# Two DRAM sums instead of three, fourteen row buffers, and accumulating scatters that trail their tile in a mixture-of-experts kernel

## What was changed

There are two DRAM sums in place of three, and all scatters alternate between them. The separate read-back of a third sum and the VectorE addition `add_two` fall away, and TensorE adds both sums; the result rows are written over the buffer of the first sum in place of the second. The row buffers `xg` go from nine to fourteen. The scatter of tile i waits until tile i+3 has been weighed for the tiles 0 to 19, i+2 for 20 to 25, i+1 for 26 to 31, and tile i itself from 32 on.

```diff
-XG, XT, AR, YR, SUMS, LATE = 9, 2, 3, 6, 3, 3
+XG, XT, AR, YR, SUMS, LATE = 14, 2, 3, 6, 2, 3
...
-        sum_c = sb("sum_c", [P, TILES, M])
+        result = sum_a
...
-        TWO = LAST - 5
-        HOME = [i % SUMS if i < TWO else (TWO + (i - TWO) % 2) % SUMS for i in range(LAST)]
+        HOME = [i % SUMS for i in range(LAST)]
+
+        BEHIND = [3 if i < 20 else 2 if i < 26 else 1 if i < 32 else 0 for i in range(LAST)]
...
-            sp.wait_ge(dma_sum[HOME[TWO - 1]], added(TWO - 1))
-            for u in range(2):
-                sp.dma_start(sum_a[:, 4 * u:4 * u + 4, :], sum_rows[HOME[TWO - 1]][:, 4 * u:4 * u + 4, :]).then_inc(dma_first[u], 16)
-            for i, to, signal in ((LAST - 2, sum_b, dma_second), (LAST - 1, sum_c, dma_third)):
+            for i, to, signal in ((LAST - 2, sum_a, dma_first), (LAST - 1, sum_b, dma_second)):
...
             def add_rows(i):
 
-                pool.wait_ge(act_y, i + 1)
+                pool.wait_ge(act_y, i + 1 + BEHIND[i])
                 if i >= SUMS:
                     pool.wait_ge(dma_sum[HOME[i]], added(i) - 16)
                 pool.indirect_dma_start(out=sum_d[HOME[i]], out_offset=bass.IndirectOffsetOnAxis(
...
-            def add_two(u):
-
-                dve.wait_ge(dma_first[u // 2], 16)
-                dve.wait_ge(dma_second[u], 16)
-                tiles = slice(2 * u, 2 * u + 2)
-                dve.tensor_tensor(sum_a[:, tiles, :], sum_a[:, tiles, :], sum_b[:, tiles, :], ALU.add).then_inc(dve_two, 1)
-
-            for u in range(4):
-                add_two(u)
...
                 add_late(u, LATE - 1)
-                pe.wait_ge(dve_two, u + 1)
+                pe.wait_ge(dma_first[u], 16)
                 add_sum(u, sum_a)
-                pe.wait_ge(dma_third[u], 16)
-                add_sum(u, sum_c, last=True).then_inc(pe_sum, 1)
+                pe.wait_ge(dma_second[u], 16)
+                add_sum(u, sum_b, last=True).then_inc(pe_sum, 1)
```

More of the change, by code:

```diff
@@ L226, in block_kernel @@
         dma_sum = [sem(f"dma_sum{i}") for i in range(SUMS)]
-        dma_first = [sem(f"dma_first{u}") for u in range(2)]
+        dma_first = [sem(f"dma_first{u}") for u in range(4)]
         dma_second = [sem(f"dma_second{u}") for u in range(4)]
-        dma_third = [sem(f"dma_third{u}") for u in range(4)]
         dma_token = sem("dma_token")
@@ L233, in block_kernel @@
         dve_token = sem("dve_token")
-        dve_two = sem("dve_two")
         pe_sum = sem("pe_sum")
@@ L493, in _ @@
                 sp.wait_ge(act_moe, 2 * u + 2)
-                sp.dma_start(out_rows[:, 2 * u:2 * u + 2, :], sum_b[:, 2 * u:2 * u + 2, :]).then_inc(dma_out, 16)
+                sp.dma_start(out_rows[:, 2 * u:2 * u + 2, :], result[:, 2 * u:2 * u + 2, :]).then_inc(dma_out, 16)
             sp.wait_ge(act_moe, TILES - 1)
-            sp.dma_start(out_rows[:, TILES - 2, :], sum_b[:, TILES - 2, :]).then_inc(dma_out, 16)
+            sp.dma_start(out_rows[:, TILES - 2, :], result[:, TILES - 2, :]).then_inc(dma_out, 16)
             sp.wait_ge(dma_out, 16 * 5)
@@ L914, in shift_result @@
                 for i in range(2):
-                    sc.activation(sum_b[:, 2 * u + i, :], sum_b[:, 2 * u + i, :], ACT.Identity,
+                    sc.activation(result[:, 2 * u + i, :], result[:, 2 * u + i, :], ACT.Identity,
                                   bias=shift[:, 2 * n + i:2 * n + i + 1]).then_inc(act_moe, 1)
@@ L920, in _ @@
             sc.wait_ge(act_moe, TILES)
-            sc.dma_start(out_rows[:, TILES - 1, :], sum_b[:, TILES - 1, :]).then_inc(dma_out, 16)
+            sc.dma_start(out_rows[:, TILES - 1, :], result[:, TILES - 1, :]).then_inc(dma_out, 16)
         @block.vector
@@ L1337, in finish @@
                 for i in range(2):
-                    m = dve.scalar_tensor_tensor(out=sum_b[:, 2 * u + i, :], in0=ps_sum[u][:, i * M:(i + 1) * M],
+                    m = dve.scalar_tensor_tensor(out=result[:, 2 * u + i, :], in0=ps_sum[u][:, i * M:(i + 1) * M],
                                                  scalar=rstd[:, 2 * n + i:2 * n + i + 1], in1=x[:, 2 * u + i, :],
```

## The computation

```python
x = L0_attn_x                                   # (4, 256, 256)
x = x + _layernorm(attn(_layernorm(x)))         # 16 heads of 128, rope, causal softmax
h = _layernorm(x).reshape(-1, 256)              # 1024 tokens
logits = h @ router_weight.T + router_bias      # 16 experts
top_val, top_idx = top_k(logits, 4); top_val = softmax(top_val)
gate_up = einsum('th,ehd->etd', h, gate_up_proj) + gate_up_proj_bias
gate = minimum(gate_up[..., ::2], 7); up = clip(gate_up[..., 1::2], -7, 7)
glu = gate * sigmoid(1.702 * gate)
out = einsum('etd,edh->eth', (up + 1) * glu, down_proj) + down_proj_bias
out = (out * router_scores.T[:, :, None]).sum(0)   # 4 experts of each token count
x = x + _layernorm(out)
```

## The kernel as it stood

| what | us |
|---|---|
| median of 3 runs | 500.48 |
| lowest and highest run | 499.14, 502.36 |
| profiled execution, its own time | 498.94 |
| span of the profiled execution | 497.0 |
| TensorE matmul busy | 470.8 (95%) |
| VectorE busy | 361.7 (73%) |
| ScalarE busy | 326.9 (66%) |
| GpSimd busy | 241.8 (49%) |

### Profiler output for the unedited kernel

One profiled execution on the slowest core, in us unless ns is written; L12 is line 12 of the kernel. 1 busy time (PEld: TensorE's weight loads), 2 busy tenths in 40 slices (PEclk: granted clock), 3 DMA queues, 4 the chain that ended last, 5 costly groups with the idle time before them and its releaser, 6 DMA issues. The chain is left out here.

```text
span 497.0 us, 11714 instructions
## 1 busy us (share of the span) xinstructions
PE 470.8 (95%) x3482; PEld 440.7 (89%) x3482; DVE 361.7 (73%) x1267; ACT 326.9 (66%) x815; POOL 241.8 (49%) x228
## 2 busy tenths in 40 slices
PE   7799999999999999999999999998599999999993
PEld 4699899999999999999999998887479999999993
DVE  3798798787875687776578798587266787876755
ACT  4878987768586777667677666575257766566612
POOL 2988884444222346445453246016635556555512
PEclk9999999999999999999999999998799999999997
DMA  8367651999500000000364355622465566566672
GB/s 255 105 207 231 215 191 60 372 369 370 175 1 1 23 26 36 24 18 33 142 237 170 128 175 218 197 61 83 67 138 91 92 98 108 93 104 101 140 192 84
DMA packets 63885, 67.49 MB, mean 136 GB/s; under 512 B 5008, under 2 KB 58704, under 8 KB 63824
## 3 DMA queue, kind: packets, MB, share of 16 engines
q1 hardware_dynamic: 55232, 55.66, 35.0%
q0 software_dynamic: 7872, 10.49, 12.2%
q10 hardware_dynamic: 720, 0.59, 0.4%
HBM read 32.63 MB, written 34.10 MB: 134 GB/s over the span
## 5 line engine op out<-in xcount | busy, mean ns | idle before, releaser
L531 POOL TENSOR_TENSOR by_sin<-by_sin,rope_sin 128x512 f32<-128x512 f32 x64 | 82.9, 1295 | 139.0 <-ACT by_sin L653 139.0
L1558 PE MATMUL bank<-xgT,gu_now 128*128 128x128 f32 x752 | 95.4, 281 | 8.3 <-issue 5.4
L1357 PE MATMUL bank<-xT_parts,qk_h 128*128 128x256 f32 x512 | 99.7, 293 | 3.6 <-DVE xT_parts L953 1.5
L1558 PEld LDWEIGHTS bank<-xgT,gu_now 128*128 128x128 f32 x752 | 90.6, 197 | 10.1 <-issue 7.6
L629 POOL DMA_INDIRECT sum_d<-y,xg x44 | 70.6, 1605 | 56.1 <-ACT y L781 49.7
L653 ACT ACTIVATE by_sin<-bank 64x512 f32<-64x512 f32 x128 | 75.8, 593 | 31.9 <-PE bank L1357 29.1
L1357 PEld LDWEIGHTS bank<-xT_parts,qk_h 128*128 128x128 f32 x512 | 79.1, 191 | 4.7 <-POOL qk_l L516 2.1
L675 ACT ACTIVATE prob<-score,row_bias 128x128 f32<-128x128 f32 (+1 forms) x128 | 57.0, 447 | 27.9 <-DVE row_bias L978 27.6
L1357 PE MATMUL bank<-xT_parts,qk_l 128*128 128x256 f32 x256 | 72.5, 283 | 0.0
L1357 PE MATMUL bank<-wv_h,xT_parts 128*128 128x256 f32 x256 | 66.6, 324 | 1.4 <-ACT V L653 1.4
L968 DVE TENSOR_TENSOR qkT<-bank,by_sin 128x512 f32<-128x512 f32 x64 | 44.3, 692 | 17.5 <-POOL by_sin L531 14.8
(11 more groups left out here) (184 smaller groups left out, 1060.1 us busy)
## 6 DMA issues: line engine op xcount, KB each, us to landing
rows_d<-blank SPq DMA_DIRECT2D x32, 576.0 KB, 7.3
gu_w<-_L_ffn_gate_up_proj_dram SPq DMA_DIRECT2D x16, 512.0 KB
xg<-rows_d SPq DMA_DIRECT2D x47, 144.0 KB
dn_w<-in_L_ffn_down_proj_dram SPq DMA_DIRECT2D x16, 256.0 KB
sum_d<-blank SPq DMA_DIRECT2D x2, 1152.0 KB, 9.8
raw_qk<-in_L_attn_wq_dram SPq DMA_DIRECT2D x16, 128.0 KB, 3.6
raw_qk<-in_L_attn_wk_dram SPq DMA_DIRECT2D x16, 128.0 KB, 3.6
raw_v<-in_L_attn_wv_dram SPq DMA_DIRECT2D x8, 256.0 KB, 2.8
```

The costliest lines, as they stand in the source:

```text
L531: pool.tensor_tensor(v, v, rope_sin[:, :].unsqueeze(1).broadcast_to([P, 2, T]), ALU.mult).then_inc(pool_sin, 1)
L1357: m = pe.matmul(out, lhs, rhs, start=first and i == 0, stop=last and i == len(terms) - 1, skip_group_check=not (first and last))
L1558: m = pe.matmul(ps_gu[i][:, (2 * s + r) * P:(2 * s + r + 1) * P], gu_now[:, i % 2, k, s, r * P:(r + 1) * P], xgT[:, i % XT, k, :], start=( ...
```

## On the chip

Faster: a run takes 0.61% less time than it did.

| | before | changed |
|---|---|---|
| median, us | 500.48 | 497.29 |
| lowest and highest of 9 runs each | 499.14, 502.36 | 496.04, 499.30 |
| profiled execution, its own time | 498.94 | 498.67 |
| span of the profiled execution | 497.0 | 496.7 |

The changed kernel takes 0.9939 of the time before (95% interval 0.9923 to 0.9955), 3.0 us less by the ratio. The two profiled executions differ by only 0.3 us, since the one before was faster than any of its kernel's nine runs and the one after slower than all but one of its own. So the traces are compared by place, not by their ends.

The account below looks back on a forecast made before the run. The prediction took TensorE to bound the expert tiles from 366 to 476 us. With 0 us elsewhere and 2 us off the stall, 500.5 - 2 = 498.5 us, between 494.5 and 502.0.

Parts of the forecast that it names:

- where the time would change: Start of the experts, 348 to 358 us: the second and third scatter move behind the stall, the only place giving time.
- the size of that gain: Stall at the start of the experts: some 2 us of it go, in a range of 0 to 5.
- the term of 0 us for all else: Expert tiles from 366 to 476 us, the end, and the smaller zero fill in the attention: 0 us expected.
- the cause of the stall: Start of the experts: a shared wait, such as a fetch of instructions, prolonged by DMA traffic of the scatters; 2 us.
- the loop from 366 to 476 us, 0 us: Expert tiles, bound by TensorE: only scatters and loads move that nothing on TensorE waits for, so 0 us.
- the rival, 509 us: Loop of 35 tiles: landings of 6.3 us make a tile 3.15 us, costing 9 us; slower by over 1%: 0.07.
- the end, 0 us: After the last scatter: order stays, TensorE still adds three late tiles and two sums, VectorE's addition was off-chain; 0 us.

## Review

### Why the prediction was right, and in which of its steps it was not

**The main cause.** Most of the gain comes from the start of the expert phase, where the accumulating scatters of the first tiles, which add weighed rows to the sums in DRAM, no longer follow GpSimd's row scatters back to back. What moves them is the trailing, by which a scatter waits until up to three later tiles have been weighed too. With the trailing taken out of the changed kernel alone, it took 499.9 us in place of 497.3; with the trailing left to the first four tiles alone, it took 497.9. ScalarE's copy after the weighing of tile 3 marks the end of a stall in which ScalarE, VectorE and TensorE all stand. Measured from the start of the last row scatter, it comes later with each accumulating scatter that GpSimd issues before it:

| kernel | sum scatters issued before the copy | last row scatter at | copy at | distance, us |
|---|---|---|---|---|
| first scatter one tile later | 0 | 347.41 | 349.97 | 2.56 |
| the same, with plain writes | 0 | 348.33 | 350.90 | 2.57 |
| changed kernel, nine row buffers | 0 | 348.39 | 350.96 | 2.57 |
| changed kernel | 1 | 347.91 | 351.83 | 3.92 |
| trailing for four tiles | 1 | 348.31 | 352.24 | 3.93 |
| kernel before with trailing | 1 | 347.28 | 351.21 | 3.93 |
| changed kernel without trailing | 2 | 348.41 | 353.72 | 5.31 |
| kernel before | 3 | 347.15 | 353.87 | 6.72 |

Each scatter makes the stall about 1.4 us longer. The table has one profiled execution of each kernel; those with the same number of scatters agree within 0.01 us. The change takes away two of three, 2.8 us at this point. Holding the first scatter as well, so that none is left, brought 495.4 us. Rows of the table that stand nowhere above, of the kernel before, of the one with the trailing for four tiles, and of the one with nine row buffers:

```profile
347.15 0.96 POOL L534 DMA_INDIRECT rows_d<-xrow,slot_of  x1 [0.30 <-issue]
...
348.31 0.96 POOL L530 DMA_INDIRECT rows_d<-xrow,slot_of  x1 [0.30 <-issue]
352.24 0.38 ACT L649 ACTIVATE xgT<-bank 128x256 f32<-128x256 f32 x1 [3.90 <-remote]
...
348.39 0.96 POOL L530 DMA_INDIRECT rows_d<-xrow,slot_of  x1 [0.30 <-issue]
350.96 0.38 ACT L649 ACTIVATE xgT<-bank 128x256 f32<-128x256 f32 x1 [0.41 <-remote]
```

**Step: where the time would change.** The prediction named the stall at 349 us as the only place that gives time, and the second and third scatter as what moves out of it. They did move out, and the larger part of the gain came from there.

**Step: the size of that gain.** The prediction took 2 us, in a range of 0 to 5. The ratios with and without the trailing, 0.9939 and 0.9979, are 0.4% apart, 2.0 us. In the traces TensorE resumed 2.04 us earlier, and 2.8 us earlier if the late arrival of that execution is counted. About 1.0 us of it is given back by the granted clock. In both traces it falls to 1.2 GHz while TensorE stands (the mean from 348 to 358 us is 0.67 before and 0.69 after), and the next 16 gate/up matmuls take 3.75 and 3.76 us in place of 2.0. (In the kernel before it had been low once already, for the gate/up product at 344.33 us, which took 3.31 us.) The kernel that resumes earlier spends more work at the low clock: its next four down matmuls took 1.91 us, those of the kernel before 1.03 us.

```profile
356.44 1.91 PE L1563 MATMUL bank<-dn_w,act 128*128 x4
```

```profile
358.47 1.03 PE L1577 MATMUL bank<-dn_w,act 128*128 x4
```

The first line is of the changed kernel, the second of the one before, both from the PE timeline. The Trainium skill, page "TensorE: Matmul & The Clock Gate", section "Part 1: The HAM clock gate", has the two levels as 1.2 and 2.4 GHz; that this trace shows one level as about half of the other agrees with it.

The clock also makes single traces a poor measure of this size. From the start of the last row scatter to the first gate/up product at full clock again, the kernel before took 13.9 us (to 361.02), the changed kernel without the trailing 12.7 us (348.41 to 361.07) and the changed kernel 12.1 us (347.91 to 360.03), so the trailing shows as only 0.5 us there, although its stall is 1.4 us shorter. The split into 2.0 us for the trailing and 1 us for the rest is that of the repeated runs.

**Step: the term of 0 us for all else, which was too small.** The sum came to 498.5 us and the median is 497.3. The changed kernel without the trailing is still at 0.9979 of the time before (0.9960 to 0.9998), about 1 us. It has two sums and fourteen buffers, and one of its differences is that only two scatters went into the stall in place of three: the third had to wait for the landing of the first, into the same sum (0.98 us before 354.17). The distance in the table, 5.31 against 6.72 us, is 1.4 us less. So two sums help at the start too, by one more wait. Whether that is the whole microsecond wasn't tried; neither were two sums alone or fourteen buffers alone.

**Step: the cause of the stall, a shared wait such as a fetch of instructions, prolonged by the scatters' DMA traffic. The fetch fell, and so did traffic as such.** That the forecast came true in spite of this is luck in part: it needed only that the stall grows with the scatters. The instruction queues show no packet from 334 us until after the stall: in the kernel before the next one lies between 355 and 356 us, after the copy at 353.87, and in the changed kernel between 353 and 354 us, after the copy at 351.83. The Trainium skill, page "Runtime: NRT & Kernel Launch", section "Instruction fetch mechanics", has each engine refill its instruction memory in blocks of 16 KiB. The profile of the kernel before agrees for one of the two queues, 30 packets with 0.49 MB; it differs for the other, 31 packets with 0.25 MB, 8 KB each, and the measurement decides. And three plain writes of 128 KB in the stall left the distance at 2.57 us, so traffic as such doesn't do it. What comes late is TensorE's signal. In the kernel before, the semaphore updates of the gate/up product, the transposes and the down product that start at 344.33, 347.44 and 347.87 us came at 353.80, 353.85 and 353.90 us, where the timeline has their last matmul begin at 347.23, 347.65 and 348.70. In the kernel with no accumulating scatter in the stall they came at 349.90, 349.94 and 350.00 us. The row scatters, which are indirect scatters too, go with the same lateness: in the kernel before, the down product whose last matmul began at 341.98 us had its update at 348.01 us, when only row scatters had been issued. The ends of matmuls are modelled in these traces, so they can't tell whether the matmuls or only their signals were late. Why GpSimd's indirect scatters hold them up, by being issued or by their own transfers, stays open.

**Step: the loop from 366 to 476 us, 0 us.** Right as a sum, and by luck in part. The reason given was that nothing on TensorE waits for these loads and scatters. That is so in the changed kernel, but only by its fourteen buffers, and the prediction didn't say so. The trailing alone on the kernel before took 511.2 us, and the changed kernel with nine row buffers 509.8 us, with 13 waits of TensorE for rows, 9.8 us in all. With nine buffers the load for tile i waits until the scatter of tile i-9 has landed, and that scatter waits until tile i-6 has been weighed; in TensorE's order two tiles' products, 2 x 2.9 us, lie between the down product of tile i-6 and the transposes of tile i. A landing took 3.4 to 5.6 us in the loop of the changed kernel and a load of rows 2.6 us in the median, together 6.0 to 8.2 us, so they often don't fit. Fourteen buffers add five tiles, and the loop stays full. They are the price of the full trailing: 12.5 us more without them by the medians (509.8 against 497.3; 14 us by the ratios, 1.0222 and 0.9939), none with them. Whether nine would do when only the first four tiles trail, which gives the same gain, wasn't tried.

**Step: the rival, 509 us, because each scatter waits for the landing two earlier.** This takes a landing of 6.3 us. By the semaphore updates of the changed kernel's trace, the landings in the loop took 3.4 to 5.6 us, where the kernel before had 3.4 to 5.9. GpSimd did wait for them more in the changed kernel (second line, from the waits of GpSimd from 366 to 476 us) than in the kernel before (first line), but TensorE was busy for 40.00 of 40 us.

```profile
POOL sum_d L629 <- DMA sum_d<-y,xg: 3.2, 2, 2.2
```

```profile
POOL sum_d L625 <- DMA sum_d<-y,xg: 15.1, 10, 2.7
```

The last scatter landed 4.6 us after its start, where the one before had taken 5.1. The Trainium skill, page "Perfetto Trace Analysis", section "DMA Instruction — SWDGE (GPSIMD)", says that the end of such an instruction is the end of the descriptors, not of the data. The trace agrees: the instruction took 1.57 us and the read-back that waits for its data was issued 4.6 us after its start.

**Step: the end, 0 us.** Not so in every execution: in the changed kernel's profiled one TensorE waits 0.4 us for the read-back of the last sum, and some 0.65 us of the lead is lost there. The first part of that read-back landed 4.6 us after its issue. In the traces with the trailing for four tiles and with the first scatter one tile later it landed after 2.8 us, and TensorE, though earlier in the second of them, did not wait; without the trailing it took 5.3 us, and TensorE waited 0.4 us again. So the wait comes with a slow read-back and not with an earlier arrival; what makes the read-back slow stays open. The addition on VectorE that fell away was off the chain, as said.

### What to carry to other kernels

Work that is off the critical path can still be placed badly: here GpSimd's first three scatters, issued back to back while the other engines were at a critical hand-over, made the stall 1.4 us longer each, and it is enough to hold those few. Read every buffer that a delayed operation frees before delaying it; the same delay cost 12.5 us more with nine row buffers than with fourteen. A single trace can hide such a gain: the clock after a pause and the landing of the last transfers differed by one to two microseconds from one trace to the next. And when several engines stop together with no producer named, look at when the semaphore updates came rather than when the producers' matmuls are drawn.

### What the runs showed of the hardware that was not expected

- Semaphore updates of TensorE came up to 6 us after the modelled end of their matmul, three of them within 0.1 us of each other (353.80, 353.85, 353.90 us), while GpSimd issued indirect scatters back to back with 0.3 us between them; with row scatters alone, an update came at 348.01 us for a matmul that began at 341.98 us. Each further accumulating scatter in that row moved the release by 1.35 to 1.41 us.
- Three plain 128 KB writes issued by SyncE in the same stretch moved it by 0.01 us.
- The return to the full clock did not follow the time at which TensorE resumed: it resumed at 354.50 us in the kernel before and at 352.46 us in the changed one, and in both its matmuls were slow until about 358.4 us. With no accumulating scatter in the stall it resumed at 350.60 us, and they were slow until about 354.4 us.
